# Projections of queries, keys, gates and values of four retention layers: fp32 products replaced by three fp32r products of rounded and left parts

### What does this kernel compute?

```python
def _retention(x, Wq, Wk, Wv, Wg, Wo, gn_s, gn_b, Dm, cos, sin):
    Q = (x @ Wq).reshape(B, S, H, DH)
    K = (x @ Wk).reshape(B, S, H, DH)
    V = (x @ Wv).reshape(B, S, H, DH)
    Q = _rotate(Q, cos, sin)
    K = _rotate(K, cos, -sin)
    att = jnp.einsum('bnhd,bmhd->bhnm', Q, K) * Dm
    Y = jnp.einsum('bhnm,bmhd->bnhd', att, V)
    ...                                   # group norm of Y
    G = jax.nn.swish(x @ Wg)
    return G * Y @ Wo
for i in range(L):                        # L = 4, D = 128, F = 256, H = 8
    Yr = _retention(_layer_norm(X, ln_scale, ln_bias), Wq[i], Wk[i], Wv[i], Wg[i], Wo[i], gn_scale[i], gn_bias[i], Dm, cos, sin) + X
    X = jax.nn.gelu(_layer_norm(Yr, ln_scale, ln_bias) @ W1[i]) @ W2[i] + Yr
```

### What was edited?

The weights of queries, keys, gates and values are split once into a rounded fp32r part (ScalarE) and what is left of them (GpSimd; VectorE for the folded values). ScalarE writes the turned tokens twice, rounded (`hT_high`) and whole (`hT`), and VectorE subtracts the two (`hT_low`) in every half layer, behind `mask_state` and ahead of `variances`. TensorE makes twelve fp32r products of 256 columns in place of four fp32 ones: tokens high by weights high, high by low, and low by high. Gates and values change places in bank 3.

```diff
 SCORE += first_block(1, experts0(1), 5, {
-    ("proj", 6): [("wo0", 0, 1), ("in1", 1)], "value": [("in2", 1)], ("rows", 0): [("in3", 1)], ("rows", 1): [("turn1", 1)],
+    ("proj", 6): [("wo0", 0, 1), ("in1", 1), ("round2", 0)], "value": [("in2", 1), ("round2", 1)], ("rows", 0): [("in3", 1), ("round2", 2)], ("rows", 1): [("turn1", 1), ("round2", 3)],
...
+        qkgv_high = sb("qkgv_high", [P, L1, 4 * P], F32R)
+        hT_high, hT_low = sb("hT_high", [P, T], F32R), sb("hT_low", [P, T], F32R)
...
             def project(m):
                 l = m // 4
-                pe.wait_ge(lnT_ready, m + 1)
+                pe.wait_ge(lnT_rounded, m + 1)
+                if m == 0:
+                    pe.wait_ge(qkg_split, L1)
+                for j in reversed(range(2)):
+                    if j == 0:
+                        pe.wait_ge(lnT_ready, m + 1)
+                    for k in range(2):
+                        dst, x_high = bank[2 + j][:, half(k)], hT_high[:, k * P:(k + 1) * P]
+                        mm(dst, x_high, qkgv_high[:, l, half(j)], start=(k == 0), stop=False, skip_group_check=True)
+                        mm(dst, x_high, low["attn1"][:, l, half(j)], start=False, stop=False, skip_group_check=True)
+                pe.wait_ge(lnT_split, m + 1)
                 for j, done in enumerate((qk_ps, vg_ps)):
                     for k in range(2):
-                        last = mm(bank[2 + j][:, half(k)], hT[:, k * P:(k + 1) * P], wqkvg[:, l, half(j)], start=True, stop=True)
+                        last = mm(bank[2 + j][:, half(k)], hT_low[:, k * P:(k + 1) * P], qkgv_high[:, l, half(j)], start=False, stop=True,
+                                  skip_group_check=True)
                     last.then_inc(done, 1)
...
                 elif kind == "fold":
                     act.wait_ge(attn1_in, 16)
                     act.wait_ge(fold_ps, 1)
-                    A(wqkvg[:, :, 2 * P:3 * P], bank[WHERE[piece][0]].rearrange("p (l c) -> p l c", l=L1), ACT.Copy).then_inc(fold_copied, 1)
+                    A(qkgv_high[:, :, 3 * P:], fold_view(piece), ACT.Copy).then_inc(fold_rounded, 1)
+                elif kind == "round2":
+                    l = n[0]
+                    act.wait_ge(attn1_in, 16)
+                    A(qkgv_high[:, l, 0:3 * P], wqkgv[:, l, 0:3 * P], ACT.Copy).then_inc(qkg_rounded, 1)
...
             def turned(m):
                 act.wait_ge(lnT_ps, m + 1)
-                A(hT[:, :], bank[2][:, 0:T], ACT.Identity, bias=W["ln_b"][:, 0:1], scale=W["ln_s"][:, 0:1]).then_inc(lnT_ready, 1)
+                for dst, done in ((hT_high, lnT_rounded), (hT, lnT_ready)):
+                    A(dst[:, :], bank[2][:, 0:T], ACT.Identity, bias=W["ln_b"][:, 0:1], scale=W["ln_s"][:, 0:1]).then_inc(done, 1)
...
+            def split_qkg(l):
+                pool.wait_ge(qkg_rounded, l + 1)
+                G.tensor_tensor(low["attn1"][:, l, 0:3 * P], wqkgv[:, l, 0:3 * P], qkgv_high[:, l, 0:3 * P], ALU.subtract).then_inc(qkg_split, 1)
...
+                elif kind == "fold":
+                    dve.wait_ge(fold_rounded, 1)
+                    V.tensor_tensor(low["attn1"][:, :, 3 * P:], fold_view(piece), qkgv_high[:, :, 3 * P:], ALU.subtract).then_inc(fold_split, 1)
...
+            def split_turned(m):
+                dve.wait_ge(lnT_ready, m + 1)
+                V.tensor_tensor(hT_low[:, :], hT[:, :], hT_high[:, :], ALU.subtract).then_inc(lnT_split, 1)
+
             def half_layer(h):
                 first, B, C, Dm = (0 <= h - i < HALVES for i in range(4))
                 fill(h, 0)
                 if B:
                     mask_state(h - 1)
+                if first:
+                    split_turned(h)
                 if C:
                     variances(h - 2)
                     weigh_gates(h - 2)
```

More of the change, by code:

```diff
@@ L43 @@
     "late0": ("wo", "sum_rows", "spread"),
-    "attn1": ("wqkvg", "ln_s", "ln_b", "gate1", "rope_own", "rope_other", "parity", "head_mask", "causal", "gn_s", "gn_b",
+    "attn1": ("wqkgv", "ln_s", "ln_b", "gate1", "rope_own", "rope_other", "parity", "head_mask", "causal", "gn_s", "gn_b",
               "wo1", "w11", "w21"),
@@ L315, in program @@
                     sq, Z, Zt = over("sq", [P, 2, D]), over("Z", [P, 2, D]), over("Zt", [P, T])
+            if n == "attn1":
+                with nc.sbuf_tensor("low_attn1", [P, L1, 4 * P], F32R) as low[n]:
+                    pass
             if n == "ffn1":
@@ L337, in program @@
         experts = W["experts0"].rearrange("p (e j c) -> p e j c", e=E0, j=4)
-        wqkvg = W["wqkvg"].rearrange("p (l c) -> p l c", l=L1)
+        wqkgv = W["wqkgv"].rearrange("p (l c) -> p l c", l=L1)
         wup = W["wup"].rearrange("p (n c) -> p n c", c=P)
@@ L398, in program @@
         values_zeroed, wide_zeroed, rest_zeroed = sem("values_zeroed"), sem("wide_zeroed"), sem("rest_zeroed")
-        fold_ps, fold_copied = sem("fold_ps"), sem("fold_copied")
+        fold_ps, fold_rounded, fold_split = sem("fold_ps"), sem("fold_rounded"), sem("fold_split")
+        qkg_rounded, qkg_split = sem("qkg_rounded"), sem("qkg_split")
         dve_step, pool_step = sem("dve_step"), sem("pool_step")
@@ L417, in program @@
             sem(n) for n in ("gate1_ps", "up1_ps", "silu1_ready", "hid1_ready", "down1_ps", "down1_added"))
-        lnT_ps, lnT_ready, qk_ps, vg_ps, v1_ready, g_ready, g_scaled = (
-            sem(n) for n in ("lnT_ps", "lnT_ready", "qk_ps", "vg_ps", "v1_ready", "g_ready", "g_scaled"))
+        lnT_ps, lnT_rounded, lnT_ready, lnT_split, qk_ps, vg_ps, v1_ready, g_ready, g_scaled = (
+            sem(n) for n in ("lnT_ps", "lnT_rounded", "lnT_ready", "lnT_split", "qk_ps", "vg_ps", "v1_ready", "g_ready", "g_scaled"))
         qk_read, qk_rotated, qkT_ps, qk_copied, state_ps, state_ready = (
@@ L442, in emptied @@
             if kind == "fold":
-                return fold_copied, 1
+                return fold_split, 1
             if kind == "turn1":
@@ L492, in y_view, with fold_view @@
             return bank[4][:, 0:T].rearrange("p (n d) -> p n d", d=DH1)
+        def fold_view(piece):
+            return bank[WHERE[piece][0]].rearrange("p (l c) -> p l c", l=L1)
         def by_head(t):
@@ L893, in _ @@
                 run(piece)
-            pe.wait_ge(fold_copied, 1)
+            pe.wait_ge(fold_split, 1)
             for h in range(HALVES + 3):
@@ L1029, in values_gates @@
                 both = pair_view(bank[3])
-                A(Vr[:, m % 2, :, :, 0:DH1], both[:, :, 0:P].rearrange("p k (h d) -> p k h d", h=H1), ACT.Copy).then_inc(v1_ready, 1)
+                A(Vr[:, m % 2, :, :, 0:DH1], both[:, :, P:2 * P].rearrange("p k (h d) -> p k h d", h=H1), ACT.Copy).then_inc(v1_ready, 1)
                 if m:
                     act.wait_ge(g_scaled, m)
-                A(Gs[:, :], both[:, :, P:2 * P], ACT.Silu).then_inc(g_ready, 1)
+                A(Gs[:, :], both[:, :, 0:P], ACT.Silu).then_inc(g_ready, 1)
             def fetch(function, i):
@@ L1149, in run @@
                     split_up1(*n)
+                elif kind == "round2":
+                    split_qkg(*n)
             def group_roots(m):
@@ L1590, in laid_out @@
     w["experts0"] = np.concatenate([up0, down0], 2)
[L1592 to L1595, removed]
+    qkgv = z(P, L1, 4, P)
+    for j, n in ((0, "q"), (1, "k"), (2, "g")):
+        qkgv[:, :, j] = a[f"L1_attn_W{n}"].transpose(1, 0, 2)
+    w["wqkgv"] = qkgv
     w["wvT1"] = a["L1_attn_Wv"].transpose(2, 0, 1)
```

### Where does the old version spend its time?

One profiled execution on the slowest core, in us unless ns is written; L12 is line 12 of the kernel. 1 busy time (PEld: TensorE's weight loads), 2 busy tenths in 40 slices (PEclk: granted clock), 3 DMA queues, 4 the chain that ended last, 5 costly groups with the idle time before them and its releaser, 6 DMA issues.

```text
span 401.0 us, 8459 instructions; the slowest of 8 cores (396.0 to 401.0 us)
## 1 busy us (share of the span) xinstructions
PE 360.1 (90%) x3168; PEld 279.1 (70%) x3168; DVE 279.2 (70%) x859; ACT 210.7 (53%) x388; POOL 155.1 (39%) x181
## 2 busy tenths in 40 slices
PE   1699988989999889898899999999999999999984
PEld 0467767656777665577688777777768777788774
DVE  2355998344798931568778787788779787787754
ACT  1546323756531186542455666655765667656552
POOL 4400341001020000053647567556666576564340
PEclk9989989999998998999899999999999999999999
DMA  6995000000000000000000000000000000000000
GB/s 161 396 330 178 1 2 2 2 2 0 2 0 2 1 2 2 2 2 2 2 0 2 2 2 0 2 2 2 0 2 0 2 2 2 2 1 16 15 1 28
DMA packets 3769, 11.73 MB, mean 29 GB/s; under 512 B 272, under 2 KB 2576, under 8 KB 3472
## 3 DMA queue, kind: packets, MB, share of 16 engines
q1 hardware_dynamic: 3728, 11.18, 8.6%
HBM read 10.66 MB, written 0.52 MB: 28 GB/s over the span
## 4 chain that ended last, share of the span: by engine, by line
PE 28%; DVE 19%; issue 5%; ACT 4%; POOL 1%; POOLq 0%; DVEq 0%
PE ps L774 6%; DVE Pr L1464 6%; PE ps L847 4%; PE ps L557 4%; PE ps L801 4%; DVE st L1220 3%; PE ps L545 2%; PE ps L784 2%; DVE xh L1229 2%; ACT hT L1009 1%; DVE hf L1378 1%; DVE acc L1387 1%; DVE mv L1224 1%; PE ps L549 1%; ACT Vr L1030 1%
## 5 line engine op out<-in xcount | busy, mean ns | idle before, releaser
L557 PEld LDWEIGHTS ps<-s_ffn,hf 128*128 128x128 f32 x544 | 69.2, 195 | 18.4 <-issue 11.7
L557 PE MATMUL ps<-s_ffn,hf 128*128 128x128 f32 x544 | 75.1, 283 | 7.7 <-ACT hf L915 3.1
L1108 POOL TENSOR_TENSOR ln_v<-mv,s_start 128x2 f32<-128x2 f32 x40 | 7.8, 196 | 146.6 <-DVE mv L1224 145.8
L1154 POOL TENSOR_TENSOR rr<-rv,s_start 128x16 f32<-128x16 f32 x16 | 46.3, 2895 | 28.4 <-DVE rv L1479 28.4
L1464 DVE TENSOR_TENSOR Pr<-ps,s_attn 128x512 f32<-128x512 f32 x64 | 39.7, 684 | 15.5 <-PE ps L801 15.5
L549 PE MATMUL ps<-xnT_high,up_high 128*128 128x512 f32 x88 | 46.1, 523 | 3.3 <-DVE hf L1378 1.4
L915 ACT ACTIVATE hf<-ps 128x512 f32<-128x512 f32 x32 | 19.0, 598 | 44.8 <-PE ps L551 44.7
L1036 ACT ACT_TABLE_LOAD x31 | 39.8, 1283 | 0.6
L551 PE MATMUL ps<-xnT_high,low_ffn 128*128 128x512 f32 x88 | 35.8, 407 | 0.0
L550 PE MATMUL ps<-xnT_low,up_high 128*128 128x512 f32 x88 | 35.7, 406 | 0.0
L774 PE MATMUL ps<-s_attn,hT 128*128 128x256 f32 x128 | 31.0, 385 | 0.0
(11 more groups left out here) (145 smaller groups left out, 765.4 us busy)
## 6 DMA issues: line engine op xcount, KB each, us to landing
s_attn<-w_attn SPq DMA_DIRECT2D x1, 3402.0 KB, 20.0
s_ffn<-w_ffn SPq DMA_DIRECT2D x1, 2944.0 KB, 27.5
s_ffn<-w_ffn SPq DMA_DIRECT2D x2, 768.0 KB, 10.4
s_attn<-w_attn SPq DMA_DIRECT2D x1, 580.5 KB, 8.0
x_in<-x SPq DMA_DIRECT2D x2, 256.0 KB, 9.6
s_ffn<-w_ffn SPq DMA_DIRECT2D x2, 256.0 KB, 7.0
out<-R SPq DMA_DIRECT2D x4, 128.0 KB, 1.9
xh<-w_fold SPq DMA_DIRECT2D x1, 320.0 KB, 10.3
```

The lines of the kernel that those rows point to most:

```text
L557: last = mm(dst[:, i * P:(i + 1) * P], lhs[j][:, k * P:(k + 1) * P], rhs_blocks[j], start=(j == 0), stop=(j == n - 1))
L1154: G.tensor_tensor(rr[:, :], rv[:, :], W["minus_half"][:, :], ALU.pow).then_inc(var_root, 1)
```

### How long did it take before?

| | before |
|---|---|
| median of 3 runs | 402.31 us (400.77 to 402.43) |
| the profiled execution | 402.79 us, span 401.0 us on its slowest core |
| spans of the 8 cores | 396.0 to 401.0 us |
| TensorE matmul busy | 360.1 us (90%) |
| VectorE busy | 279.2 us (70%) |
| ScalarE busy | 210.7 us (53%) |
| GpSimd busy | 155.1 us (39%) |
| TensorE busy from 240 to 280 us | 38.28 of 40 us, granted clock 1.00 |
| matmuls of the four projections | 128 records, busy 31.0 us |

### What did the forecast say?

It took TensorE, all but full in the half layers (38.3 of 40 us), and its wait for xm as the bound. Terms of +3.3, +0.7, -1.0 and under 0.3 us made +3 us: 405.0 us, range 399 to 408.5.

### Did it help?

Run time went up by 0.52%.

With the change the kernel takes 405.0 us (median), before it 401.9 us. The ratio is 1.0052 (95% interval 1.0036 to 1.0069), so it is slower by 2.1 us (1.4 to 2.8). The medians differ by more than that because the times of the changed kernel fall into two groups, 402 to 403 and 404 to 406 us, and because the medians, unlike the ratio, count two slow executions after (436 and 437 us, the cores of one die at a lower granted clock) and one before (425 us).

What follows compares the result with a forecast made beforehand.

Steps and rivals of the forecast that it cites:

- The products themselves: TensorE, each of 16 half layers: twelve fp32r products take 1.4 us against 1.72 for four fp32, 0.35 us less, 5.6 in all.
- The delay of xm: VectorE's chain in the half layers: the subtraction, waiting for ScalarE's second copy, makes xm 0.55 us later.
- The even steps: Six even steps that turn xm: TensorE and xm are tied, so each loses 0.55 us, 3.3 us in all.
- The odd steps: Seven odd steps that turn xm: 0.5 us to spare, so xm is about 0.1 us late in each, 0.7 in all.
- The first three half layers: Half layers without a turning of xm: each gains 0.35 us from the products, -1.0 us in all.
- The preparation: Rounding of the weights and the longer fold: taken together as under 0.3 us.

### Why was the prediction right, and where its terms were wrong?

The forecast was 405.0 us with slower as the likeliest outcome, and the kernel came out slower by 2.1 us (ratio 1.0052), within the range. The delay that it rests on is there, and it takes the products' gain away. But the loss was placed in the half layers, and most of it lies elsewhere. Four of its terms were off, two of them in sign, and they in part cancel: that the sum came near, and that 405.0 is also the median after, is luck.

**Main cause.** The products on TensorE became shorter, but what was added for them costs more than they give. The kernel works in steps, one for each half layer that is projected. In them ScalarE's second copy and VectorE's subtraction make `xm`, the input of TensorE's next piece, 0.5 us later: the twelve steps in the middle took 153.35 us before and 153.30 after, and with both additions left out 149.74 us. With both left out the whole kernel ran at 0.993 of the time before (0.9908 to 0.9953), although it kept the preparation of the weights. And that preparation, done once, costs 1.7 us. The second and third step cost another 0.8 us.

**The products themselves: right.** Twelve fp32r products of 256 columns were put at 1.4 us against 1.72 for four in fp32; measured is 1.43 us. With fp32 products and both additions the twelve steps take 154.99 us, 1.7 more than after the change.

**The delay of xm: right in size, incomplete in its cause.** It was forecast at 0.55 us and laid to VectorE's subtraction, which waits for ScalarE's second copy. It is 0.52 us by the distance from ScalarE's first copy to `xm`. But with the subtraction left out the delay stayed (the chain gained 0.06 us, and VectorE sat idle 0.38 us for ScalarE's square, which stands behind the second copy). With the second copy left out the subtraction still held up the reduction, and 0.32 of the 0.52 us stayed. The twelve steps became 0.7 and 1.5 us shorter by the two removals alone, and 3.6 us by both: either addition alone keeps most of the delay.

**The even steps: a term too large.** The delay was counted in full, +0.55 us in each of six steps. Measured is +0.25 us. The forecast took TensorE's turning of `xm` for what bounds the step, since `xm` was ready only 0.09 us before TensorE took it. What bounded it before was ScalarE's queue behind the products. Values and gates stood ahead of the turned `xm`, so ScalarE took it 0.74 us after TensorE had begun to turn it, and TensorE waited for that copy (six waits, 1.6 us in all). With `xm` later the queue is empty, and ScalarE takes it after 0.48 us. So the products' gain does reach an even step: with both additions left out these steps are 0.30 us shorter than before, though TensorE turns `xm` only 0.02 us earlier in them. The kernel with fp32 products and both additions shows it without the new products: `xm` late by 0.5 us, the even steps longer by 0.25.

**The odd steps: a sign wrong.** Forecast was +0.1 us each, measured is -0.26 us. TensorE waits 0.2 us for `xm` and turns it 0.07 us later in the step than before, as foreseen. But the products end earlier, and ScalarE is through with values and gates earlier: in the odd step that TensorE begins near 306 us it takes the turned `xm` 3.89 us into the step, where it was 4.10, and TensorE's product of it starts at 4.58 and not 4.72. With fp32 products and both additions the odd steps stay at 13.05 us (13.03 before), so their gain is that of the products.

**The first three half layers: a sign wrong.** They were to gain 0.35 us each, because no `xm` is turned there. They took 0, +0.31 and +0.52 us. In the second one queries and keys are complete later, since their last product is the tenth of twelve and was the second of four. VectorE's rotation now waits for it; before and after:

```profile
180.61 0.69 DVE L1450 TENSOR_TENSOR rot<-ps,s_attn 128x512 f32<-128x512 f32 x1
```

```profile
179.05 0.69 DVE L1484 TENSOR_TENSOR rot<-ps,s_attn 128x512 f32<-128x512 f32 x1 [0.43 <-PE ps L793]
```

That is 2.64 us into the step (which starts at 177.97) and 2.96 us (176.09). The step stays at 11.91 us with both additions left out. With fp32 products and both additions, where queries and keys are complete at the third product of four, the rotation comes 0.44 us later than before and the step takes 12.03 us, 0.43 more than before. In the third step the additions delay the reduction and the rotation as everywhere; without both it is 12.24 us as before.

**The preparation: the term that was most too small.** It was put at under 0.3 us and is 1.7 us (0.74, 0.78 and 0.18 in three stretches of the trace). The subtraction for the folded values holds the bank that the next piece on TensorE needs: TensorE waits 0.78 us, and without that subtraction the stretch behind the folding is at its old 14.00 us (14.73 with it). And while GpSimd subtracts the weights, VectorE's scaled subtractions of tokens stand still (0.93 and 1.18 us where they took 0.59); with GpSimd's work moved elsewhere their stretch is at its old 21.3 us (22.1 without the move), but 0.57 us appear in the next one, where it holds up another instruction of VectorE (0.64 us in place of 0.18). The 0.18 us of the third stretch were not taken apart.

The sum was to be +3 us and is +2.1 (+2.3 by the trace). Added to the 402.3 us before, +3 us gives 405.3 us and not 405.0. The forecast put the loss in the half layers; by the trace the twelve middle steps are even, the second and third cost 0.8 us together, the tail gives back 0.2, and the preparation costs 1.7 us.

**What stays open.** A stretch in which TensorE's granted clock falls towards the lower of its two levels (1.2 GHz) lies in the third step on most cores, before and after. On the slowest core after the change it is twice as long as on others (windows of 4 us, two of the slowest core, then one of the core that was spared: the busy time of PE, PEld, DVE, ACT and POOL with the number of instructions, the granted clock, the share of DMA and GB/s; the clock is 0.56 and 0.58 on the one, 1.00 on the other):

```profile
196.00:200.00 4.00, 3.05 (x20) 2.48 (x23) 2.98 (x22) 0.60 (x1) 2.03 (x3) 0.56 0.01 4
200.00:204.00 4.00, 4.00 (x49) 3.52 (x42) 1.08 (x8) 0.38 (x1) 0.90 (x2) 0.58 0.00 0
```

```profile
196.00:200.00 4.00, 3.05 (x50) 2.71 (x53) 3.78 (x24) 0.97 (x2) 2.75 (x4) 1.00 0.02 6
```

That step took 12.76 us on the spared core, 14.1 to 14.3 on most and 15.68 on the slowest. In the profiles of the four kernels that keep both additions in this step (the changed one, the one with fp32 products, the two with GpSimd's subtractions moved), 6 of 32 cores had the long form; in those of the kernel before and of the three with an addition left out, none of 32. That may be why the times after fall into two groups, and it is not shown: no run here changes this step alone. Nor is it shown why three of eight cores before, and none after, lost clock in the preparation.

### What carries over to other kernels?

Before a faster product is put in, look at everything that waits behind it, on every engine, and at which wait ends last. The next piece in TensorE's order had an input ready with 0.09 us to spare in one kind of step and 0.5 us in the other, but the steps could gain 0.3 us in both kinds, because ScalarE's reading of the products bounded them. Two additions on two engines that feed the same chain can hide behind each other, so take them away singly and together before one is blamed. Work that is done once is not free: count the wait for its bank, and what the engines beside it do while it runs.

### What did the runs show of the hardware?

VectorE and GpSimd got in each other's way. Two TENSOR_SCALAR instructions of 128x128 fp32 took 0.59 us together without GpSimd's subtractions, and 0.93 and 1.18 us when a TENSOR_TENSOR of 384 columns ran on GpSimd. In both cases they end 0.34 us behind its end (113.22 and 113.56; 117.34 and 117.68), which is the length of one of the two: the first of them was held until GpSimd was done. With GpSimd's subtractions moved, a TENSOR_SCALAR of 128x16 took 0.64 us in place of 0.18 and ended 0.04 us behind GpSimd's end; with the subtractions 512 columns wide, a TENSOR_TENSOR of 128x8 took 1.20 us in place of 0.17 and ended 0.02 us behind it. The Trainium skill says, in "SBUF — State Buffer", section "Who interferes with whom", that VectorE in a two-port mode and GpSimd lock each other out for a whole instruction, and that `tensor_scalar` can enter such a mode; the trace agrees for the TENSOR_SCALAR instructions, though it does not show their mode.

Not every instruction of GpSimd did this. The power of 128x16 elements (2.89 us by the profile, 308.91 to 311.80) runs over the same kind of TENSOR_SCALAR at 309.11, which takes 0.59 us all the same. By that section's rule of a lock for the whole instruction it would have waited some 2.7 us; the measurement decides. How long a bar of GpSimd is in the profile did not tell here how long it held VectorE up.
